# Bf16 expert tables cast within the delta-rule stage, and wider pieces of f32 weights in the first expert stage

### What does this kernel compute?

```python
x = x + attn_a(layernorm(x), w_qkv, w_o)      # softmax over one head: v @ w_o
x = x + ffn(layernorm(x), Wg, W1, b1, W2, b2) # first expert stage (g = 0)
x = x + attn_b(layernorm(x), ...)             # causal conv, delta rule, EMA, Wo
x = x + ffn(layernorm(x), Wg, W1, b1, W2, b2) # last expert stage (g = 1), same weights

def ffn(x, Wg, W1, b1, W2, b2):               # 8 experts, top 2, D 1024, H 2048
    probs = softmax(x @ Wg)
    topk_p, topk_i = top_k(probs, 2)
    order = argsort(topk_i.reshape(-1))
    xs = x[order // 2]
    for e in range(8):
        h = relu(xs @ W1[e] + b1[e])
        ye = h @ W2[e] + b2[e]
        y = y + (e_sorted == e) * ye
    return zeros.at[order // 2].add(y * p_sorted)
```

### What was edited?

Two tables in DRAM, `w1bfd` and `w2bfd`, take a bf16 copy of all expert weights. GpSimd issues the copy as 128 DRAM-to-DRAM transfers of 128 rows by 2048 columns, eight in each of 16 iterations of the delta-rule stage (slots 2 to 9). The last expert stage waits for all of them and then loads each layer with one indirect transfer of 16384 bf16 columns. The first expert stage still reads f32, in two pieces of 8192 columns (`WP` 2) where it had four of 4096; the pieces of the ninth tile in order are issued at steps 1, 3, 5, 7, in the last stage whole layers at steps 1 and 4.

```diff
-WP = 4
+WP = 2
...
+    w1bfd = dint("w1bfd", [1024, 16384], BF16)
+    w2bfd = dint("w2bfd", [1024, 16384], BF16)
...
+        widx = sb("widx", (128, 40), U32)
...
-            return 16 * WP * (n * g + place[k] + (2 if half_of[k] == 0 else 1))
+            m = place[k] + (2 if half_of[k] == 0 else 1)
+            return 16 * WP * m if g == 0 else 16 * (WP * n + m)
...
-                        for m in range(WP):
-                            i = v.tensor_scalar(vidx[:, m:m + 1], vmax[:, :], float(WP), float(m), ALU.mult, ALU.add)
+                        for m in range(WP if g == 0 else 1):
+                            i = v.tensor_scalar(vidx[:, m:m + 1], vmax[:, :], float(WP if g == 0 else 1), float(m),
+                                                ALU.mult, ALU.add)
...
-                for m in range(WP):
-                    i = v.tensor_scalar(widp[:, 40 * m:40 * m + NTI], wf[:, 0:NTI], float(WP), float(m),
-                                        ALU.mult, ALU.add)
+                if g == 0:
+                    for m in range(WP):
+                        i = v.tensor_scalar(widp[:, 40 * m:40 * m + NTI], wf[:, 0:NTI], float(WP), float(m),
+                                            ALU.mult, ALU.add)
+                else:
+                    i = v.tensor_copy(widx[:, 0:NTI], wf[:, 0:NTI])
...
+                def whole(lay, k):
+                    j = tile_of[k]
+                    pool.indirect_dma_start(
+                        out=(w1S, w2S)[lay][half_of[k]], out_offset=None, in_=(w1bfd, w2bfd)[lay],
+                        in_offset=IndirectOffsetOnAxis(ap=widx[:, j:j + 1], axis=0),
+                        bounds_check=bc_w, oob_is_err=False).then_inc(S[f"gw{lay + 1}{half_of[k]}"], 16)
...
                 def weights(lay, k):
-                    for m in range(WP):
-                        piece(lay, k, m)
+                    if g == 0:
+                        for m in range(WP):
+                            piece(lay, k, m)
+                    else:
+                        whole(lay, k)
...
+                if g == 1:
+                    pool.wait_ge(S["wc1"], 1024)
+                    pool.wait_ge(S["wc2"], 1024)
                 for lay in range(2):
-                    for m in range(WP):
-                        n = 16384 // WP
+                    for m in range(WP if g == 0 else 1):
+                        n = 16384 // (WP if g == 0 else 1)
                         pool.indirect_dma_start(
-                            out=(w1S, w2S)[lay][0][:, n * m:n * (m + 1)], out_offset=None, in_=(w1v, w2v)[lay],
+                            out=(w1S, w2S)[lay][0][:, n * m:n * (m + 1)], out_offset=None,
+                            in_=(w1v, w2v)[lay] if g == 0 else (w1bfd, w2bfd)[lay],
...
-                        for m in (k - 1,) if k < LEAD - 1 else (k - 1, k):
-                            piece(m // WP, LEAD, m % WP)
+                        if g == 0:
+                            if k % 2 == 1:
+                                m = k // 2
+                                piece(m // WP, LEAD, m % WP)
+                        elif k in (1, 4):
+                            whole(k // 4, LEAD)
...
                 for s in range(15):
+                    if 0 <= i < 16 and 2 <= s < 10:
+
+                        m = 8 * i + s - 2
+                        e, c = slice(128 * (m // 16), 128 * (m // 16 + 1)), slice(2048 * (m // 2 % 8), 2048 * (m // 2 % 8 + 1))
+                        pool.dma_start(out=(w1bfd, w2bfd)[m % 2][e, c],
+                                       in_=(w1r_d, w2r_d)[m % 2][e, c]).then_inc(S[("wc1", "wc2")[m % 2]], 16)
                     if fb is not None and s < 12:
```

More of the change, by code:

```diff
@@ L165, in loads @@
             n = NA + 1 if half_of[k] == 0 else NTI - NA
-            return 16 * WP * (n * g + place[k] + (2 if half_of[k] == 0 else 1))
+            m = place[k] + (2 if half_of[k] == 0 else 1)
+            return 16 * WP * m if g == 0 else 16 * (WP * n + m)
         def biases(g, k):
-            return loads(g, k) // WP
+            n = NA + 1 if half_of[k] == 0 else NTI - NA
+            return 16 * (n * g + place[k] + (2 if half_of[k] == 0 else 1))
         cctx = ExitStack()
@@ L296, in build_nc @@
             "ast", "asd", "ars", "axl", "asum", "asc", "aum", "auc", "arow",
-            "ldg", "ldk", "gst", "gsd", "grs", "gxl", "gtp", "gev0", "gev1", "glm", "vlg", "voh", "vmm", "vix",
+            "wc1", "wc2", "ldg", "ldk", "gst", "gsd", "grs", "gxl", "gtp", "gev0", "gev1", "glm", "vlg", "voh", "vmm", "vix",
             "rz", "rexp", "rmask", "rmm", "rte", "rpos", "rcw", "rct", "rce", "b2m", "b2a", "spl", "xsc",
@@ L1525, in _ @@
             pool.reg_mov(bc_p, 1024 * WP - 1)
+            bc_w = nc.gpsimd.alloc_register("bcw")
+            pool.reg_mov(bc_w, 1023)
             bc_b = nc.gpsimd.alloc_register("bcb")
@@ L1559, in ffn @@
                     pool.wait_ge(S["zx"], 16)
+                if g == 1:
+                    pool.wait_ge(S["wc1"], 1024)
+                    pool.wait_ge(S["wc2"], 1024)
                 for lay in range(2):
-                    for m in range(WP):
-                        n = 16384 // WP
+                    for m in range(WP if g == 0 else 1):
+                        n = 16384 // (WP if g == 0 else 1)
                         pool.indirect_dma_start(
-                            out=(w1S, w2S)[lay][0][:, n * m:n * (m + 1)], out_offset=None, in_=(w1v, w2v)[lay],
+                            out=(w1S, w2S)[lay][0][:, n * m:n * (m + 1)], out_offset=None,
+                            in_=(w1v, w2v)[lay] if g == 0 else (w1bfd, w2bfd)[lay],
                             in_offset=IndirectOffsetOnAxis(ap=vidx[:, m:m + 1], axis=0),
-                            bounds_check=bc_p, oob_is_err=False).then_inc(S[f"gw{lay + 1}0"], 16)
+                            bounds_check=bc_p if g == 0 else bc_w, oob_is_err=False).then_inc(S[f"gw{lay + 1}0"], 16)
                 pool.indirect_dma_start(
@@ L1580, in ffn @@
                 for lay in range(2):
-                    pool.wait_ge(S[f"gw{lay + 1}0"], 16 * WP * ((NA + 1) * g + 1))
+                    pool.wait_ge(S[f"gw{lay + 1}0"], 16 * WP if g == 0 else 16 * (WP * (NA + 1) + 1))
                     weights(lay, 0)
```

### What did one profiled run look like?

One profiled execution on the slowest core, in us unless ns is written; L12 is line 12 of the kernel. 1 busy time (PEld: TensorE's weight loads), 2 busy tenths in 40 slices (PEclk: granted clock), 3 DMA queues, 4 the chain that ended last, 5 costly groups with the idle time before them and its releaser, 6 DMA issues.

```text
span 2884.3 us, 40970 instructions; the slowest of 8 cores (2671.4 to 2884.3 us)
## 1 busy us (share of the span) xinstructions
PE 2105.2 (73%) x14358; PEld 1290.7 (45%) x14358; DVE 985.7 (34%) x1941; ACT 675.7 (23%) x1278; POOL 1103.6 (38%) x1322
## 2 busy tenths in 40 slices
PE   1326888977788602999999999862278999889980
PEld 0202444433344301888888888642034444344430
DVE  3642212221122134455555555434411222122215
ACT  3300111111111102454454545424011111111110
POOL 0152555544343424223232223211535555444434
PEclk9557999999899855999999999975589999999995
DMA  9584442497815294001010100007854314581419
GB/s 247 134 224 146 95 96 59 73 179 123 146 45 153 68 318 138 30 24 45 24 45 23 45 24 30 31 18 178 237 161 96 85 45 86 135 175 45 158 37 349
DMA packets 180963, 314.99 MB, mean 109 GB/s; under 512 B 106896, under 2 KB 107024, under 8 KB 171296
## 3 DMA queue, kind: packets, MB, share of 16 engines
q0 software_dynamic: 128000, 147.31, 25.3%
q1 hardware_dynamic: 52768, 165.08, 16.7%
HBM read 1565.42 MB, written 118.23 MB: 584 GB/s over the span
## 4 chain that ended last, share of the span: by engine, by line
PE 55%; DMA 13%; DVE 8%; issue 8%; another core or an unknown queue 7%; ACT 5%; POOL 3%; DVEq 0%; SPq 0%; ACTq 0%; POOLq 0%
PE pb L528 16%; PE pb L500 14%; PE pb L767 5%; DMA w1A<-ys_d,posu 4%; PE pb L568 4%; DMA w2A<-w2r,widp 3%; PE pb L786 2%; PE pbt L749 2%; PE pbt L514 2%; DMA res<-x 2%; DMA res<-w2r,widp 1%; PE pbt L487 1%; DVE res L1263 1%; PE pb L682 1%
## 5 line engine op out<-in xcount | busy, mean ns | idle before, releaser
L500 PE MATMUL pb<-w1A,xall 128*128 128x512 bf16 x1664 | 395.6, 393 | 84.5 <-DMA w1A<-w1r,widp 48.3
L1291 DVE TENSOR_TENSOR xall<-pb,b1rep 128x512 bf16<-128x512 f32 x312 | 203.5, 687 | 626.1 <-remote 326.5
L528 PE MATMUL pb<-w2A,xall 128*128 128x512 bf16 x1664 | 388.0, 393 | 26.2 <-DMA w2A<-w2r,widp 24.8
L1538 POOL DMA_INDIRECT w1A<-w1r,widp x208 | 206.3, 992 | 381.5 <-DVE xall L1291 303.8
L885 ACT ACTIVATE xall<-pbt 128x1024 bf16<-128x1024 bf16 x156 | 156.6, 1023 | 727.0 <-remote 441.7
L500 PEld LDWEIGHTS pb<-w1A,xall 128*128 128x128 bf16 x1664 | 163.7, 101 | 295.4 <-issue 129.9
L528 PEld LDWEIGHTS pb<-w2A,xall 128*128 128x128 bf16 x1664 | 165.5, 101 | 228.4 <-issue 55.2
L1538 POOL DMA_INDIRECT w2A<-w2r,widp x208 | 205.8, 989 | 155.9 <-PE pb L528 70.4
L500 PE MATMUL pb<-res,xall 128*128 128x512 bf16 x832 | 202.9, 394 | 45.8 <-issue 25.7
L1280 DVE COPY xall<-pb 128x512 f32<-128x512 f32 x78 | 54.0, 692 | 521.8 <-PE pb L528 358.4
L879 ACT COPY xall<-pb 128x512 f32<-128x512 f32 x78 | 45.7, 586 | 657.4 <-PE pb L528 537.2
(11 more groups left out here) (285 smaller groups left out, 3406.3 us busy)
## 6 DMA issues: line engine op xcount, KB each, us to landing
ys_d<-xall SPq DMA_DIRECT2D x78, 512.0 KB
x_d<-res SPq DMA_DIRECT2D x48, 512.0 KB
xall<-xs_d SPq DMA_DIRECT2D x78, 256.0 KB
res<-x_d SPq DMA_DIRECT2D x4, 4096.0 KB
xs_d<-w1A SPq DMA_DIRECT2D x1, 9984.0 KB, 72.1
res<-x SPq DMA_DIRECT2D x8, 1024.0 KB, 30.2
Crtile<-x_d SPq DMA_DIRECT2D x16, 512.0 KB, 4.2
Crr<-x_d SPq DMA_DIRECT2D x16, 512.0 KB, 3.7
```

What stands on the lines that cost most here:

```text
L500: i = pe.matmul(pb[q][:, :], xT[k % 2][:, c * 128:(c + 1) * 128], w1[:, c * HF + 512 * q:c * HF + 512 * (q + 1)], start=(c == 0), stop=(c ...
L528: i = pe.matmul(pb[4 + m][:, :], hT[:, c * 128:(c + 1) * 128], w2[:, c * D + m * 512:c * D + (m + 1) * 512], start=(c == 0), stop=(c == 15))
L1291: v.tensor_tensor(hb[:, hs], pb[q][:, :], b1rep[half_of[k]][:, hs], ALU.add).then_inc(S["hb"], 1)
L1538: pool.indirect_dma_start(out=(w1S, w2S)[lay][half_of[k]][:, n * m:n * (m + 1)], out_offset=None, in_=(w1v, w2v)[lay], in_offset=IndirectO ...
```

### What were the times without the change?

| | us |
|---|---|
| median of 3 runs | 2888.58 (2869.72 to 2954.57) |
| the profiled execution's own time | 2886.18 |
| its span on the slowest core, core 3 | 2884.3 |
| spans of cores 0 to 3 | 2846.9, 2869.0, 2840.4, 2884.3 |
| spans of cores 4 to 7 | 2687.4, 2671.4, 2693.7, 2687.1 |
| TensorE busy | 2105.2 (73%) |
| GpSimd busy | 1103.6 (38%) |
| VectorE busy | 985.7 (34%) |
| ScalarE busy | 675.7 (23%) |
| q0, the queue of GpSimd's transfers | 147.31 MB out, 25.3% of 16 engines |
| q1, the queue of SyncE's transfers | 165.08 MB, 16.7% of 16 engines |

### What was expected?

TensorE was taken to bound the last stage, waiting for weights at each change of expert. From 2888 us, 75 came off (30 + 25 + 20) and 15 was added for casts: 2828 us, between 2745 and 2895.

### What happened to the run time?

Run time went down by 3.6%.

| | before | changed |
|---|---|---|
| median | 2879.15 (2868.15 to 2954.57, 4 runs) | 2764.62 (2761.96 to 2789.64, 4 runs) |
| ratio of the undisturbed runs | | 0.9636, 95% interval 0.9566 to 0.9706 |
| profiled execution, its own time | 2886.18 | 2789.64 |
| spans of cores 0 to 3 | 2846.9, 2869.0, 2840.4, 2884.3 | 2788.1, 2691.0, 2643.0, 2692.8 |
| spans of cores 4 to 7 | 2687.4, 2671.4, 2693.7, 2687.1 | 2679.1, 2653.9, 2669.8, 2622.9 |

The medians are of all four runs; the three undisturbed runs of before have 2869.7 us in the middle. The kernel is faster by 3.6%. Some executions of either kernel have one die at a lower clock and take longer; they are left out of the comparisons, and "undisturbed" means that.

What follows compares the result with a forecast made beforehand.

Steps and rivals of the forecast that it cites:

- the first expert stage, put at nothing: First expert stage: two pieces for four save GpSimd some 0.99 us instructions, but bytes stay and TensorE waits for transfers: 0 us.
- The last stage's tiles: Last expert stage: bf16 halves reads and ends conversion; 30 us of waits removed, 25 for partly hidden waits and clock.
- The opening: Start of last expert stage: the router's scatter queues behind DMA engines full with f32 weights; bf16 tables gain 20 us.
- The casts: Delta-rule stage: bandwidth is free, little of GpSimd's 119 us of issues reaches TensorE; 15 us charged, slower row loads included.
- its own rival: Delta-rule stage: 119 us of GpSimd issues stand before TensorE's next needs, total about 2932 us; slower by over 2% given 0.13.
- The slowest core stays one of the first die: Whole kernel: the other die's cores end near 2690 us, so the slowest core remains on the first die.

### Why the prediction had the direction right and the size too small

The forecast was 2828 us, 60 us under the 2888 us that it started from. The measured gain was 115 us by the medians of all runs (2879.2 to 2764.6), 105 by those of the undisturbed ones. The time lay within the stated range.

**The main cause.** The larger part of the gain comes from the wider pieces of weights, through the number of transfers that GpSimd issues. With two pieces of f32 in place of four in both expert stages and nothing else, the kernel went from 2872.0 to 2805.8 us (fastest undisturbed runs, one chip), 66 us. With the casts and the bf16 tables but four pieces it only came to 2865.0. The two do not add up: 66 and 7 us alone, over 100 together, so how much each is worth depends on which comes first. Before the change, TensorE on cores 0 to 3, the first die, paused again and again within running accumulations, up to 46.7 us a stage and core, in waits that the profile puts down to "issue" (it shows nothing that TensorE waited for); with wider pieces they were at most 0.6 us in the tiles of a stage. In the changed kernel, added dummy transfers that move nothing brought them back (24 to 58 us in the first stage, on cores 4 to 7 of another chip), and cores 5 and 7 ended some 90 us later. With an eighth of the indices in each dummy they came back as well, so the issues count and hardly the packets.

**The step that failed: the first expert stage, put at nothing.** The prediction said that two pieces in place of four save GpSimd some instructions, "but the bytes stay, and the transfers are what TensorE waits for: 0 us". The bytes did stay. But the transfers were only a part of what TensorE waited for: on core 3 its tiles had 68.5 us of waits for weights and 45.8 us on issue, after the change 65.4 and none. The stage's tiles (from the first matmul of layer 1 to the last of layer 2) fell from 756 to 676 us and its opening (from the router's first transpose to the first of these matmuls) from 138 to 114; with the wider pieces alone they took 678 and 114. Of the tiles' 80 us, some 27 are matmuls that ran shorter: TensorE was busy for 611 us where it was 638, at a granted clock of 0.94 where it was 0.93. Only core 0 stayed (751 and 751): of the first die it stuttered least (2.1 us), and it receives most sets of weights, six in this stage against four on core 3 and three on cores 4 to 7. After the change it is the slowest core, so of the 104 us that core 3 won in this stage the kernel's time sees 31 (894 on core 3 before, 863 on core 0 after, opening and tiles).

**The last stage's tiles, forecast -55 us (30 for waits on weights, 25 for waits partly hidden and the clock).** Between the slowest cores they fell by 64 us, on core 3 by 90, on core 0 by 76. The waits for weights on core 3, 32.3 us before, were to fall by 30 and fell to 18.6, by 14; with wide f32 pieces alone, which end the pauses, they had risen to 44.1, so it is against that kernel that the tables took off 25. On core 0 they fell from 98.4 to 42.3 us, and there they are most of what was won: the core that now ends last gained 59 us in all. On the second die, where nothing stutters, the tables can be read almost pure: in four pieces the tiles went from 640-661 to 619-626 us, and wide f32 pieces did nothing (644-660). What was missing is the stutter, 33.8 us on core 3. The term counted only waits for weights and what hangs on them, and in the same stretch the largest row of all was `PE pb L500 <- issue: 29.2, 52, 1.9`.

**The opening, forecast -20 us.** Between the slowest cores it fell from 119 to 103 us, 16 us, but not for the reason given, and the number is in part luck. The prediction had the router's scatter behind full DMA engines that move f32 weights. With the bf16 tables in four pieces the opening took 119 us on core 3 and 105 or 106 on the second die, exactly as before; with f32 weights in two pieces it took 108 and 99 to 101. So the number of issues did this as well. GpSimd's 32 scatter instructions take 39.5 us from first to last in each of these kernels, before and changed included. The DMA engines did empty. Windows of core 3 that begin 7 and 9 us after the first weights of this stage are asked for and end before the scatter (before, then changed; the last three numbers are the clock, the DMA share and GB/s):

```profile
2000.00:2025.00 25.00, 7.76 (x104) 6.53 (x102) 7.90 (x22) 9.89 (x10) 3.55 (x4) 0.50 1.02 160
```

```profile
1920.00:1945.00 25.00, 6.22 (x84) 5.14 (x82) 12.82 (x41) 8.13 (x8) 0.00 (x0) 0.50 0.63 266
```

The engines were full and are now idle for a third of it, which TensorE did not have to wait for.

**The casts, forecast +15 us.** The delta-rule stage went from 694 to 714 us on cores 0 and 3, 20 us. The terms under that sum were off both ways. An issue takes 0.52 us of GpSimd and not 0.93, so 66 us in all. Bandwidth was not free: 64 MB were to take 360 us of full DMA, half of the stage, but the share went from 0.10 to 0.93. The cost comes through small loads that now stand in line. Changed kernel, core 3, all waits of the delta-rule stage's row tile:

```profile
  DMA Crtile<-x_d: 29.0, 5
```

before:

```profile
  DMA Crtile<-x_d: 1.9, 1
```

The cores bear this out: where these waits are 26 to 31 us (cores 0, 3, 4, 5, 6) the stage got longer by 20 to 24 us, with 14 and 17 us (cores 2, 7) by 11 and 12, and with 7 us (core 1) not at all. The casts themselves, changed kernel, core 3:

```profile
L1673 POOL DMA_DIRECT2D w1bfd<-w1r x64: 515/518/632, 1039.0 to 1723.3; - x64
...
DMA to landing us min/median/max: 5.0/17.1/62.2
```

GpSimd's issues did not hold TensorE up in this stage, as the prediction argued against its own rival (119 us on the path, 2932 us). With the casts alone the delta rule took 704 to 718 us.

**"The slowest core stays one of the first die"** held. The prediction gave no reason for the distance between the dies, and there were two: the stutter (cores 1 to 3) and more changes of expert (core 0). Comparing stage by stage core 3 with a core of the other die would have shown it before: 756 us against 656 on core 5 for the same 39 tiles in the first stage, with 68.5 and 48.1 us of waits for weights. So 20 us of the 100 us gap are waits for weights, and 45.8 us are waits on issue.

**What stays open.** How an issue on GpSimd reaches TensorE, and why on one die only, which differs between chips. Other instructions of GpSimd in the place of the dummies were not tried. Late instructions are not it: the traces hold the transfers that fetch instructions, and in none of the 62, 62 and 64 pauses of core 3 in both stages and core 2 in the first did one of them end. How far core 0 stuttered before on the chip where the wide pieces were run alone is not known, as no trace of the kernel before was taken there; two other kernels with four pieces (the casts with the tables, and the casts alone) had 25.6 and 38.5 us of waits on issue on core 0 in the tiles of both stages. The Trainium skill, SBUF — State Buffer, section "SBUF: two separate sides", says that a DMA cannot be slowed by a compute operation and vice versa. No run here tests the ports of SBUF by themselves, so none contradicts it; but with GpSimd's issues added, TensorE paused for 24 to 58 us, in whatever way they reach it, and the pauses mostly follow a train of issues rather than lie under it.

### What carries over to other kernels?

Read all of TensorE's waits, those on "issue" too, and compare the same stage on two dies before you price a change: a gap between dies that the waits for data do not cover is a cost of its own. Count the transfers that GpSimd issues, the empty ones included; an out-of-bounds index saves the bytes, but the issue still takes 0.99 us and may cost TensorE more than that. Sum a wait over the stage's own stretch in each kernel: stages move when a kernel gets faster, and one window for both cuts a part off. When a term is won on a core that is not the last one to end, only what the next slowest core leaves is seen in the time.

### What did the runs show of the hardware?

- Indirect transfers issued on GpSimd, nine to a tile of about 18 us, made TensorE pause between matmuls of one accumulation (16 to 76 us a stage with dummies of 16 indices, 24 to 58 us with 128), almost only on one die of the chip: the first on one chip, the second on another. With five a tile or fewer it was at most 0.9 us.
- Converting copies from DRAM to DRAM (f32 to bf16, 2048 columns a row) fill the DMA engines to 0.93 at 130 GB/s (core 3); plain loads moved 301 GB/s at 0.98. The median time from issue to landing of 512 KB written was 17.1 us and the longest 62.2 us on core 3, and row loads that took 4.3 us took 6.7 us on core 0 (medians; 4.2 and 5.4 us on core 3).
